# Binary convolution block with group norm: VectorE's differences back to back, GpSimd's additions behind them, a group's scalars spread over four steps

### What is the reference?

```python
def _L0_conv_ref(x, w1, gamma1, beta1, mean1, var1, w2, gamma2, beta2, mean2, var2):
    out = _pad(x)                       # one row below, one column left and right
    out = _conv(bsign(out), bsign(w1))
    out = jax.nn.relu(_bn(out, gamma1, beta1, mean1, var1))
    out = _pad(out)
    out = _conv(bsign(out), bsign(w2))
    out = _bn(out, gamma2, beta2, mean2, var2) + x
    return jax.nn.relu(out)
...
x = x + _L0_conv_ref(_gn(x), w1, ..., var2)
```

### Which lines change?

VectorE's step now begins with the layer 1 difference, which so follows the layer 0 difference that ends the step before; the statistics of the first half and their aggregation come after it. The fold of a group stands in the step with `t % 4 == 2` instead of `== 1`. GpSimd's additions of image i wait also until the layer 1 difference of image i + 4 is done, and in a step with a fold until its two small two-input operations are done. The scalars of a group, nine operations and the bias in one go before, stand in four consecutive steps: the first between the two halves of an image's additions, three, two, and the last three with the bias ahead of the additions of the next three steps. The rest of the diff rewrites helpers (arguments that every step has unrolled anyway); the increments of semaphores for plain images go, and the values waited for are counted without them.

```diff
@@ vector: step @@
-                moments(0, *at(AHEAD, *now))
-                aggregate(*at(AHEAD - 1, *now))
-
-                b = (t - j) // BATCH + 1
-                folding = j == 1 and (tt is None or b < NB)
+                b = t // BATCH + 1
+                folding = t % BATCH == 2 and b < NB
                 chain = (b * BATCH + BATCH - 1, folds(b), scals(b - 1) + 2)
+                differences(1, t - 1)
                 if folding:
                     fold(0, *chain)
-                differences(1, *at(-1, *now))
-                if folding:
                     fold(1, *chain)
                     fold(2, *chain)
-                if tt == B + 2:
-                    finish(B - 3)
-                residual(*at(-3, *now))
-                if tt is not None and t - 2 in range(*SEEDS):
-                    late_seed(*at(-2, *now)[:2])
+                moments(0, t + AHEAD)
                 if folding:
                     fold(3, *chain)
-                else:
-                    moments(1, *at(AHEAD, *now))
-                differences(0, *at(1, *now))
+                aggregate(t + AHEAD - 1)
                 if folding:
                     fold(4, *chain)
-                    moments(1, *at(AHEAD, *now))
-                if tt is not None and B - TAIL <= t - 4 < B - 3:
+                if t == B + 2:
+                    finish(B - 3)
+                residual(t - 3)
+                if t - 2 in range(*SEEDS):
+                    late_seed(t - 2)
+                moments(1, t + AHEAD)
+                differences(0, t + 1)
+                if B - TAIL <= t - 4 < B - 3:
                     finish(t - 4)
@@ gpsimd @@
-            def add_input(i, j, t):
-
-                if not has(i, t):
-                    return
-                wait_apart(pool, v_ready, i + 1)
-                tail = t is not None and i >= B - TAIL
-                for h in range(ADDS // HALVES if tail else ADDS):
+            def add_input(i, h0, h1):
+
+                if not 0 <= i < B - 1:
+                    return
+                if h0 == 0:
+                    pool.wait_ge(v_ready, i + 1)
+                    pool.wait_ge(diffs_ready[1], min(i + 5, B))
+                    if (i + 5) % BATCH == 2 and 2 * BATCH <= i + 7 < B:
+                        pool.wait_ge(fold_step, folds((i + 7) // BATCH) + 2)
+                for h in range(h0, min(h1, ADDS // HALVES) if i >= B - TAIL else h1):
                     xi = image(i)[:, half(h, ADDS)]
-                    nc.gpsimd.tensor_tensor(xi, xi, u[:, j, half(h, ADDS)], ALU.add).then_inc(out_ready, 1)
+                    nc.gpsimd.tensor_tensor(xi, xi, u[:, i % BATCH, half(h, ADDS)], ALU.add).then_inc(out_ready, 1)
...
-            def step(t, j, tt):
-                now = (t, j, tt)
+            for t in range(END + 1):
+                b = (t + 2) // BATCH
                 if t == BATCH - 1:
-                    scalars(BATCH, 1, CHAINS[4][0] - BATCH)
-                    bias(BATCH)
-                elif j == 2 and BATCH < t and t + 2 < B:
-                    scalars(t + 2, (t + 2) // BATCH)
-                    bias(t + 2)
-                if tt is None or t - 5 < B - 1:
-                    add_input(*at(-5, *now))
-
-            seq(0, END + 1, step)
+                    scalars(1, 0, SCAL, CHAINS[4][0] - BATCH)
+                    bias(1)
+                elif 2 <= b < NB and t % BATCH == 3:
+                    scalars(b, 1, 4)
+                elif 2 <= b < NB and t % BATCH == 0:
+                    scalars(b, 4, 6)
+                elif 2 <= b < NB and t % BATCH == 1:
+                    scalars(b, 6, SCAL)
+                    bias(b)
+                add_input(t - 5, 0, 2)
+                if 2 <= b < NB and t % BATCH == 2:
+                    scalars(b, 0, 1)
+                add_input(t - 5, 2, ADDS)
```

More of the change, by code:

```diff
@@ L171, in chain_of, with plain, paired, bank @@
             return [i < c1 for _, c1 in CHAINS].index(True)
[L173 to L186, removed]
-        def added(i):
[L190 to L196, removed]
+        def plain(l, i):
+            return l == 0 and (i < BATCH or (i % BATCH == PLAIN and i < B - BATCH))
+        def paired(l, i):
+            return sum(not plain(l, n) for n in range(i + 1))
+        def added(i):
+            return sum(ADDS // HALVES if n >= B - TAIL else ADDS for n in range(i + 1))
+        def bank(l, i):
+            return acc[0 if i >= LATE else l][:, i % 2]
         def even_odd(tile):
@@ L211, in by_parity, with has @@
             return rows.rearrange("p (r e c) -> p e r c", e=2, c=W)
[L213 to L229, removed]
+        def has(i):
+            return 0 <= i < B
         END = B + 4
@@ L275, in sign_w2, with sign, threshold @@
                 nc.scalar.activation(w_sign[:, 1], w_raw[:, 1], ACT.Sign, scale=th_sign[:]).then_inc(w_signed, 1)
-            def sign(i, j, t):
-                if not has(i, t):
+            def sign(i):
+                if not has(i):
                     return
-                if t is not None and i < len(LAST_CHAIN) * BATCH:
+                if i < len(LAST_CHAIN) * BATCH:
                     act.wait_ge(scal_step, chain_scals(chain_of(i)) + 1)
                 else:
-                    act.wait_ge(scal_step, scals((i - j) // BATCH) + 1)
-                if t is None or i >= SLOTS[0]:
+                    act.wait_ge(scal_step, scals(i // BATCH) + 1)
+                if i >= SLOTS[0]:
                     act.wait_ge(conv_done[0], i - SLOTS[0] + 1)
-                nc.scalar.activation(even_odd(planes[0][:, j]), by_parity(image(i)), ACT.Sign,
+                nc.scalar.activation(even_odd(planes[0][:, i % BATCH]), by_parity(image(i)), ACT.Sign,
                                      bias=neg_mean[:, i:i + 1]).then_inc(planes_ready[0], 1)
-            def threshold(i, j, t):
-                if not has(i, t):
+            def threshold(i):
+                if not has(i):
                     return
-                q = j % 2
+                q = i % 2
                 act.wait_ge(conv_done[0], i + 1)
-                if t is not None and i == 0:
+                if i == 0:
                     act.wait_ge(threshold_ready, 1)
                     act.wait_ge(pads_ready, 2)
-                if t is None or i >= 2:
+                if i >= 2:
                     act.wait_ge(shared_done[1], i - 1)
@@ L303, in threshold, with seed, relu @@
                                      ACT.Sign, bias=th_bias[:]).then_inc(planes_ready[1], 1)
-            def seed(l, i, j, t):
-                if not has(i, t):
+            def seed(l, i):
+                if not has(i):
                     return
-                if plain(l, i, j, t):
-                    pass_over(act, l, seeded, j)
+                if plain(l, i):
                     return
-                if l == 1 and t is not None and i in range(*SEEDS):
+                if l == 1 and i in range(*SEEDS):
                     return
-                sums = bank(l, i, j, t)
-                act.wait_ge(shared_done[l], paired(l, i, j))
+                sums = bank(l, i)
+                act.wait_ge(shared_done[l], paired(l, i))
                 nc.scalar.copy(sums[:, 1, :], sums[:, 0, :]).then_inc(seeded[l], 1)
-            def relu(i, j, t):
-                if not has(i, t):
+            def relu(i):
+                if not has(i):
                     return
-                act.wait_ge(bias_ready, (i - j) // BATCH + 1)
-                if t is not None and i == B - 1:
+                act.wait_ge(bias_ready, i // BATCH + 1)
+                if i == B - 1:
                     for h in range(HALVES):
                         act.wait_ge(tail_u, h + 1)
-                        nc.scalar.activation(u[:, j, half(h)], u[:, j, half(h)], ACT.Relu, bias=z_bias[:, i:i + 1],
+                        nc.scalar.activation(u[:, i % BATCH, half(h)], u[:, i % BATCH, half(h)], ACT.Relu, bias=z_bias[:, i:i + 1],
                                              scale=rstd[:, i:i + 1]).then_inc(tail_v, 1)
@@ L329, in relu @@
                 act.wait_ge(u_ready, i + 1)
-                nc.scalar.activation(u[:, j, :], u[:, j, :], ACT.Relu, bias=z_bias[:, i:i + 1],
+                nc.scalar.activation(u[:, i % BATCH, :], u[:, i % BATCH, :], ACT.Relu, bias=z_bias[:, i:i + 1],
                                      scale=rstd[:, i:i + 1]).then_inc(v_ready, 1)
[L333 to L337, removed]
+            for t in range(-1, END):
+                threshold(t - 1)
+                seed(0, t)
+                sign(t + 1)
+                if t == 0:
                     sign_w2()
-                seed(1, *at(-2, *now))
-                relu(*at(-4, *now))
-            seq(-1, END, step)
+                seed(1, t - 2)
+                relu(t - 4)
         @block.vector
@@ L350, in _, with moments, aggregate @@
             dve.wait_ge(cleared, CLEARS)
-            def moments(h, i, j, t):
-                if not has(i, t):
+            def moments(h, i):
```

(109 more changed lines are left out.)

108 lines of the change are left out of this document (50 added, 58 removed).

### What did one profiled run look like?

One profiled execution on the slowest core, in us unless ns is written; L12 is line 12 of the kernel. 1 busy time (PEld: TensorE's weight loads), 2 busy tenths in 40 slices (PEclk: granted clock), 3 DMA queues, 4 the chain that ended last, 5 costly groups with the idle time before them and its releaser, 6 DMA issues.

```text
span 163.4 us, 2363 instructions
## 1 busy us (share of the span) xinstructions
PE 141.8 (87%) x625; PEld 59.6 (36%) x625; DVE 146.6 (90%) x288; ACT 133.1 (81%) x150; POOL 135.8 (83%) x232
## 2 busy tenths in 40 slices
PE   7676999799999999998999899999999976999500
PEld 2223444244344434443444244433444332344100
DVE  3599999999999999999999999999997839986990
ACT  3347757899979998999799989999799995769730
POOL 1754524927999899998999899989999899999990
PEclk9999999999999999999999999999999999999985
DMA  5999999999995503333143303540333306333577
GB/s 154 354 414 403 410 395 398 365 388 400 400 411 228 217 19 130 128 128 128 77 169 142 128 0 129 207 180 6 128 130 128 128 0 251 138 128 128 198 292 281
DMA packets 10524, 34.49 MB, mean 211 GB/s; under 512 B 1296, under 2 KB 1296, under 8 KB 10512
## 3 DMA queue, kind: packets, MB, share of 16 engines
q1 hardware_dynamic: 10368, 34.35, 53.5%
q10 hardware_dynamic: 144, 0.00, 0.0%
HBM read 17.57 MB, written 16.78 MB: 210 GB/s over the span
## 4 chain that ended last, share of the span: by engine, by line
POOL 72%; DVE 12%; issue 5%; DMA 3%; PE 2%; ACT 1%; SPq 1%; POOLq 1%; DVEq 0%
POOL xs L661 58%; DVE bn L362 6%; POOL rstd L644 4%; DMA xs<-x 3%; DVE u L434 2%; POOL z_bias L651 2%; PE acc L708 2%; POOL neg_mean L639 2%; DVE diffs L408 1%; POOL gtmp L643 1%; POOL mean_shift L647 1%; POOL y_scale L646 1%; POOL gtmp L642 1%; POOL gtmp L640 1%; POOL gtmp L645 1%
## 5 line engine op out<-in xcount | busy, mean ns | idle before, releaser
L661 POOL TENSOR_TENSOR xs<-xs,u 128x256 f32<-128x256 f32 x116 | 98.6, 887 | 0.0
L748 PE MATMUL acc<-diffs,w_sign 128*128 128x512 bf16 x324 | 80.0, 383 | 4.7 <-DVE acc L443 2.5
L748 PEld LDWEIGHTS acc<-diffs,w_sign 128*128 128x128 bf16 x324 | 30.7, 97 | 47.0 <-DVE diffs L408 6.1
L408 DVE TENSOR_TENSOR diffs<-planes 128x1088 bf16<-128x1088 bf16 x54 | 44.1, 819 | 2.9 <-ACT planes L302 2.8
L730 PE MATMUL acc<-planes,w_sum 128*128 128x512 bf16 x162 | 44.5, 383 | 1.7 <-DVE u L434 1.7
L434 DVE SCALAR_TENSOR_TENSOR u<-acc,y_scale,xs 128x512 f32<-128x512 f32 x62 | 43.2, 737 | 2.9 <-POOL xs L661 2.8
L362 DVE BATCH_NORM_STATS2 bn<-xs 128x6 f32<-128x512 f32 x64 | 41.5, 673 | 3.1 <-DMA xs<-x 3.1
L302 ACT ACTIVATE planes<-acc,th_bias 128x1024 bf16<-128x1024 f32 x32 | 35.5, 1109 | 5.3 <-PE acc L748 3.5
L287 ACT ACTIVATE planes<-xs,neg_mean 128x1024 bf16<-128x1024 f32 x32 | 36.8, 1151 | 3.2 <-POOL neg_mean L599 2.4
L330 ACT ACTIVATE u<-u,z_bias,rstd 128x1024 f32<-128x1024 f32 x31 | 38.4, 1240 | 0.8 <-DVE u L434 0.8
L316 ACT COPY acc<-acc 128x512 f32<-128x512 f32 x50 | 29.4, 588 | 8.9 <-PE acc L730 8.9
(11 more groups left out here) (59 smaller groups left out, 45.8 us busy)
## 6 DMA issues: line engine op xcount, KB each, us to landing
xs<-x SPq DMA_DIRECT2D x31, 512.0 KB, 5.3
out<-xs SPq DMA_DIRECT2D x27, 512.0 KB, 2.6
out<-xs SPq DMA_DIRECT2D x10, 256.0 KB, 2.3
w_raw<-w SPq DMA_DIRECT2D x2, 384.0 KB, 6.3
xs<-x SPq DMA_DIRECT2D x2, 256.0 KB, 2.9
prm_sb<-prm ACTq DMA_DIRECT2D x1, 4.0 KB, 2.9
```

The source lines that it names most:

```text
L408: nc.vector.tensor_tensor(diffs[l][:, q].rearrange("p e r c -> p e (r c)"), even, odd, ALU.subtract).then_inc(diffs_ready[l], 1)
L661: nc.gpsimd.tensor_tensor(xi, xi, u[:, j, half(h, ADDS)], ALU.add).then_inc(out_ready, 1)
L748: ins = nc.tensor.matmul(sums[:, e, :], w_sign[:, l, e * KW + k, :], diffs[l][:, q, e, :, k:k + W], start=False, stop=(k == KW - 1), skip_ ...
```

### What were the times without the change?

| | before |
|---|---|
| time, median of 3 | 165.26 us (164.87 to 165.59) |
| profiled execution, its time | 165.17 us |
| profiled execution, its span | 163.4 us |
| VectorE (DVE) busy | 146.6 us, 90% |
| TensorE (PE) busy | 141.8 us, 87% |
| GpSimd (POOL) busy | 135.8 us, 83% |
| ScalarE (ACT) busy | 133.1 us, 81% |
| share of the chain that ended last | POOL 72%, DVE 12% |

### What happened to the run time?

Run time went up by 2.1%.

| | before | after |
|---|---|---|
| time, median | 165.06 us (164.55 to 165.59) | 168.47 us (168.36 to 168.63) |
| span of the profiled execution | 163.4 us | 166.5 us |
| VectorE busy | 146.6 us | 149.9 us |
| GpSimd busy | 135.8 us | 136.7 us |
| share of the chain that ended last | POOL 72%, DVE 12% | POOL 40%, DVE 32% |

The ratio is 1.0207, with a 95% interval of 1.0171 to 1.0242: 3.4 us slower, where 4 us faster was forecast. The time lies outside the range of 157.5 to 166.0 us.

The account below looks back on a forecast made before the run. The prediction took GpSimd and VectorE, sharing an image's work, to bound the kernel from 42 us on. Gains of 2.5 us over five groups, 1 us from VectorE's wait and 0.5 in the tail made 165.3 - 4 = 161.3 us, range 157.5 to 166.0.

Parts of the forecast that it names:

- what the hold-ups cost: GpSimd's 16 additions a group: 12.97 us, 11.5 if VectorE's two-input operations did not hold them up.
- that the additions would run behind the differences: GpSimd's steady groups: additions start behind two back-to-back differences, about 17.0 us a group; 0.5 us a group, 2.5 over five.
- that the scalars would lie inside the differences: GpSimd's steps: two to four scalars fill its wait, mostly inside the 1.35 us of differences, replacing a 4.5 us stop.
- The rival: Six groups: additions' waits and VectorE's threshold wait, 0.5 us a group each; 171 us at worst, 168 if half; slower 0.19.
- the additions' own waits: GpSimd, without slack: additions also wait where nothing collided; 0.5 us a group over six groups at worst.
- VectorE's wait for ScalarE's threshold: VectorE, layer 1 difference moved forward: waits about 0.4 us an image; 0.5 us a group over six groups at worst.
- VectorE's wait for an addition: VectorE ahead of the tail: one wait of 2.8 us, from GpSimd's stop for scalars; 1 us taken back.
- the 0.5 us of the tail: The tail's 28 additions, 24.62 us: at most 4.6 us to be had, limited by the convolution, so 0.5 us.
- The bound that was named as the next: ScalarE's share of a group of four images, 16.6 us, as the next bound after GpSimd.

### Why was the prediction wrong?

The prediction was 161.3 us; measured were 168.47 against 165.06 before. In what follows, additions are GpSimd's sums of the relu's output with the input, 16 to a group of four images, and differences are VectorE's subtractions of two sign planes, seven to a group.

**The main cause.** GpSimd, which had no idle time before, takes 13.7 us for a group's 16 additions instead of 12.97, because five of the group's seven differences on VectorE now hold additions up and four did before. This makes the group of four images 18.22 us instead of 17.46. That GpSimd's work sets the time was shown by cutting one addition in 16 short: the kernel took 165.69 us, 2.8 less, its group 17.80. And with both added waits taken out GpSimd did not idle at all, its additions took 13.65 us, its group 18.1 and the kernel 167.93. GpSimd's new list is enough for most of the loss: alone beside VectorE's old order it gave 167.89 us, with 13.6 to 14.1 us for 16 additions. Of this the spread of the scalars alone makes 1.3 us (166.51 us), and the waits of the additions the rest. Of the 3.1 us in the profile, 1.2 had arisen by the time the first of these groups began; with the two differences back to back as the only change that group began 1.3 us late too.

**Right: what bounds the kernel, and what the hold-ups cost.** The prediction read that GpSimd and VectorE were both full and held each other up. The trace after bears it out: two additions alone take 1.42 us, four beside one difference 3.38, four beside two 3.75, so a difference costs the additions about 0.5 us. The Trainium skill, SBUF — State Buffer, section Who interferes with whom, says that a VectorE operation with two inputs in SBUF contends with a GpSimd operation that reads SBUF, and that one with at most one SBUF input, outside the modes that use two ports, does not. The trace agrees: beside VectorE's residual sum (one input in PSUM) and statistics two additions took 1.42 us, their floor.

**The step that failed: that the additions would run behind the differences.** The sum put a GpSimd step at 1.35 us of differences, with the scalars inside, and 2.9 us for four additions that meet nothing: 11.6 us of additions and 5.4 for the rest, 17.0 a group. Measured were 13.7 us of additions and 4.5 for the rest. An addition that waits for a difference runs behind it only if GpSimd is early enough to wait, and its waits in a steady group come to 0.19 us. In two steps of four the difference that the additions waited for had been over for 2.1 to 2.2 us when they began (82.2 and 84.33, 86.8 and 89.03), and they met the next one 0.3 to 0.4 us later. Taking both waits out of the changed kernel moved it only from 168.47 to 167.93 us. A wait can hold an engine back from a meeting, and cannot bring forward one that is late. Being early would not have been enough either: in three steps of four the next difference begins 2.5 us after the last one ended, and four additions take 2.84.

**Also wrong: that the scalars would lie inside the differences.** One stretch in four did (77.9 to 79.4 us, beside the two differences from 77.55), and two of its scalars then took 0.55 us instead of 0.20. The two other long ones, 82.9 to 84.3 and 88.0 to 89.1 us, lay beside VectorE's residual sums, where there is nothing to avoid. Before, the one stretch of 4.5 us was long enough to cover two differences in full and the end of a third. In it the power (1.02 us from 92.20) ran beside a difference that took 0.70 us from 92.74, without cost to either. Splitting the stretch gave that cover up.

**The rival was right in sign and partly in mechanism.** The prediction named a slower end, 168 us if half of it showed, and 168.47 came out; that the figure fits so well is partly luck. It charged the additions' own waits, which cost 0.5 us, and VectorE's wait for ScalarE's threshold, at up to 0.4 us an image. The second exists, once in a group of four: 0.41 us after, and 0.56 us with the two differences back to back as the only change. With that change alone the wait is the pace: the kernel took 167.64 us, and 165.94 us once one of a group's four moved differences was left in its place, the one whose image TensorE takes longest over (12 products in the first layer instead of 9). In the changed kernel the same exception left the group at 18.23 us, but the difference there took 0.47 us longer, as much as the wait had been, so it is not shown what the wait costs there. The two limits, 18.07 us for VectorE's differences back to back alone and 18.1 for GpSimd without its waits, lie so near each other that undoing one part leaves most of the loss.

**The gain that was forecast as 1 us from VectorE's wait for an addition, and the 0.5 us of the tail.** The wait fell, from 2.8 to 0.7 us, but it lies behind the sixth group's start, and that stretch became no shorter: from the sixth group's start to the end it is 166.5 - 129.30 = 37.2 us after and 163.4 - 126.30 = 37.1 before. Neither gain reached the time.

**The bound that was named as the next** was ScalarE, at 16.6 us a group. By the same window of the trace before, TensorE's share is larger, 19.40 / 20 x 17.46 = 16.9 us. No group came down to either, so it did not decide the outcome.

**The part with a real use.** With VectorE's list as changed, GpSimd's scalars in one stretch and no added waits the kernel took 171.89 us: the fold comes a step later, and a GpSimd that wants all scalars at once idles 1.25 us a group for it. With the scalars spread, and still no added waits, it took 167.93, so the spread wins 4.0 us there. It cures a loss that the later fold made.

What stays open: no run shows what makes the 0.8 us by which the back-to-back differences without their wait stay slower than before (half of it has arisen by the first of these groups), nor how the additions' waits cost 1.4 us with VectorE's old order and 0.5 us with the new one. Nor was the rewriting of the helpers, which drops the semaphore increments for plain images, run by itself.

### What carries over to other kernels?

Where two engines hold each other up and both are full, a wait on the fuller one may not part them, and here it did not: first compare its start with what it would wait for, and the other engine's gap with the work that should go into it. If it is late already, or the gap is too short, only less work or another order is left to try. Look at what a long stretch of small operations covers on the other engine before splitting it. And where an operation is moved forward on an engine with no slack, look in the trace for the step in which its input is latest; one of four steps can set the price.

### What did the runs show of the hardware?

A meeting costs the additions about 0.5 us, not the full length of the difference: four additions with two differences beside them take 3.75 us instead of 2.84. A difference of 0.70 us takes 1.2 to 1.3 at worst. Not every two-input operation of GpSimd holds VectorE up for as long as it lasts. In the timeline of the kernel before:

```profile
92.20 1.02 POOL L644 TENSOR_TENSOR rstd<-gtmp,neg_half 128x4 f32<-128x4 f32 x1
...
92.74 0.70 DVE L408 TENSOR_TENSOR diffs<-planes 128x1088 bf16<-128x1088 bf16 x1
```

The difference starts in the middle of the power of a 128x4 tile and takes its usual 0.70 us. The Trainium skill, SBUF — State Buffer, in its section SBUF: two separate sides, says that whichever starts first gets the shared pair of ports for the whole instruction and the other fully blocks. For this power on a small tile the trace does not bear that out.
